# Edge scores of a graph layer: products turned onto feature partitions, positive part by the scalar engine, feature sum by 32-bit one-column products on TensorE

## Chip, core and metric

One core of a Trainium2 chip runs the whole program. The metric is the device time of one launch in microseconds (us). The kernel before was timed three times, and one more execution was profiled.

## What is computed

A graph has 3125 nodes with 128 features and 103,125 directed edges. The first part of the program makes `y`, a node table, by three hops over a count matrix of edges, a product and a layer normalisation. The second part is an attention over edges, cut here to what matters:

```
edge_feat = concat([x[src], x[tgt]], axis=1)      # x is y here
h   = relu(edge_feat @ W1 + b1)                   # W1: 256 x 128
w   = sigmoid(h @ W2 + b2)[:, 0]                  # W2: 128 x 1
agg = segment_sum(w[:, None] * x[src], tgt)
out = layernorm(x + agg) * gamma + beta           # then + x, and layernorm again
```

Since `edge_feat @ W1` is a row of `P = y @ W1[:128]` chosen by the source plus a row of `Q = y @ W1[128:] + b1` chosen by the target, the kernel tables `P` and `Q` for all nodes and only picks rows for each edge. A score `z` is the positive part of such a sum, multiplied by `W2` and added over 128 features.

## The kernel before

**Two kinds of edge work.** Targets are in blocks of 128 nodes. The edges to the first 14 blocks are handled as 116 *batches* of 4 tiles of 128 edges. Their source rows (`P` and `y`, each split in a high and a low 16-bit half) are gathered from HBM by GpSimd into `G`, one tile a gather (L891), 464 gathers in all. `G` holds 32 tiles, and the gather for a tile may start once PE has finished with the batch eight before (`agg_psum`, L1802). The edges to the last 11 blocks (`DENSE`) are handled as 143 *units* (`TOTAL`), each a pair of buckets of slots, without a gather: one-hot matrices in `turned_hot` pick rows out of tables in SBUF.

**The order of steps** is written out by hand. `STEPS` is 148, with at most one batch and at most one unit in each; `batch_at` spreads the 116 batches over the steps, and unit u is fetched at step u + 3 (`LEAD`). Each engine runs its part of each step in a fixed order and waits on semaphores.

**A batch, before.** PE (`scored`) adds the gathered source rows into `bank[0..1]` with the identity as weights (L1783, 2 products of 512 columns), then the target rows through a one-hot of 32 rows (L1787, 8 products of 128 columns). Edges are on partitions. DVE (`scores`, L1346) takes the positive part, multiplies by `W2` and accumulates over the 128 features, once for each tile, which gives `zs`. ACT makes two sigmoids of it (L2082, L2083), DVE splits the weight in two 16-bit halves (L1357) and spreads it over a target one-hot (L1363), and two steps later PE (`sums`, L1802, 12 products of 20 columns) adds the weighted `y` rows into `bank[2]`, from where DVE adds them to `aggT` (L1375).

**A unit, before.** PE (`fetch_pair`) makes the score sums in `bank[5]` (L1826, L1827, L1828: 12 products of 128 columns), then the `y` rows in `bank[3..4]` (L1835, 4 of 256 columns). DVE (`score_pair`, L1412) takes the positive part times `W2` over all 512 columns; ACT sums each of 4 tiles over its features (L2104), and makes two sigmoids (L2110, L2111). DVE splits and spreads the weights (L1421, L1428), and PE (`sum_pair`, L1848, 4 of 256 columns) adds the weighted rows into `bank[7]` two steps after the fetch. ACT copies the `y` rows out of PSUM (`copy_rows`, L2093). After each 13 units `fold_parts` (L1859) folds the block's parts with 4 products in 32 bits, 11 times in all. `turn_pair` (L1396) builds the one-hots.

After the last step PE turns `aggT` (L1895), and two rounds of layer normalisation in groups of blocks end the program (L2137 and others). Ahead of the hops, `hop0` on DVE (L1242) starts after a wait for the weights' loads.

Of the kernel before, what the change touches and what calls it, by code (L numbers as in the profile page):

```python
# [5 lines left out]
def gnn_kernel(nc, x, src, dst, w0, w1, b1, w2, b2, gamma, beta, out):  # L6
# [3 lines left out]
    ET = mybir.EngineType  # L10

    P = 128
# [23 lines left out]
    X_MAX, X_MIN = 16.0, 1.0 / 16  # L36
    GROUP = 4
# [26 lines left out]
    STEPS = TOTAL + LEAD + 2  # L64
    assert BUCKETS % 2 == 0 and UNITS >= 13 and BATCHES_POOLED <= STEPS and UNITS * 8 <= P
# [3 lines left out]
    for b in range(BATCHES_POOLED):  # L69
        batch_at[b * STEPS // BATCHES_POOLED] = b  # L70

# [15 lines left out]
    with ctx:  # L87
# [58 lines left out]
        turned_hot = [carve(region, taken, [8 * P], f16) for _ in range(2)]  # L146
        slots_here = [carve(region, taken, [8 * P], f16) for _ in range(3)]
        hot = [carve(region, taken, [2, HD, 2], f16) for _ in range(2)]
        hot_weights = [carve(region, taken, [4, HD, 2], f16) for _ in range(2)]
        hot_end = taken[0]  # L150
        y_rows = [carve(region, taken, [2, 4 * D], f16) for _ in range(3)]
        att = carve(region, taken, [DENSE, D])
        terms = [carve(region, taken, [4, D]) for _ in range(2)]
        q_pair = [carve(region, taken, [2, D], f16) for _ in range(2)]
        pair_z = [carve(region, taken, [4]) for _ in range(2)]
        pair_w = [carve(region, taken, [4]) for _ in range(2)]
        pair_split = [carve(region, taken, [2, 2, 2], f16) for _ in range(2)]
# [41 lines left out]
        base = {k: sb(f"base{k}", [1, NBAT + 4], i32) for k in (0, 2)}  # L199
# [16 lines left out]
        b2s = sb("b2s", [P, 1], f32)  # L216

# [78 lines left out]
        PQ = [sb(f"PQ{i}", [P, 2 * D], f32) for i in range(2)]  # L296
        Ps = [PQ[i][:, 0:D] for i in range(2)]
        Qs = [PQ[i][:, D:2 * D] for i in range(2)]
        q16 = [sb(f"q16{i}", [P, 2, D], f16) for i in range(2)]
        first_targets = sb("first_targets", [P, 1], f32)  # L300
        tiles_before = sb("tiles_before", [P, 1], f32)
        spare = t1 + t2
        unused = [PQ[i // 2][:, i % 2 * D:(i % 2 + 1) * D] for i in range(4)]
# [3 lines left out]
        wsplit = [sb(f"wsplit{i}", [P, TPB, 2], f16) for i in range(2)]  # L307
        ohW = [sb(f"ohW{i}", [P, TPB, 2, JW], f16) for i in range(2)]
# [7 lines left out]
        excess = sb("excess", [P, 7], f32)  # L316
# [67 lines left out]
        z_ready = sem("z_ready")  # L384
# [32 lines left out]
        pair_weights_split = sem("pair_weights_split")  # L417
        turned_ready = sem("turned_ready")
        pair_psum = sem("pair_psum")
        pair_z_ready = sem("pair_z_ready")  # L420
        pair_summed = sem("pair_summed")
        pair_w_ready = sem("pair_w_ready")
# [140 lines left out]
        def _(sp):  # L563
# [21 lines left out]
            for i, a in enumerate((b1, w2.rearrange("k o -> (k o)"), gamma, beta)):  # L585
                sp.dma_start(vec[:, i, :], a.rearrange("(o k) -> o k", o=1).broadcast_to([P, D]))\
                  .then_inc(w_loaded, 16)
            sp.dma_start(b2s[:, :], b2.rearrange("(o k) -> o k", o=1).broadcast_to([P, 1]))\
# [350 lines left out]
        def _(dve):  # L939
# [373 lines left out]
            dve.wait_ge(w_loaded, 16 * 7)  # L1313
# [11 lines left out]
            link = chained(dve, "prep", 11, 1)  # L1325
# [15 lines left out]
            def scores(n, p, q):  # L1341
                b = n * BPS + q
                m = tiles_of(b)
                dve.wait_ge(s_psum, b + 1)
                for i in range(m):
                    z = nc.vector.scalar_tensor_tensor(  # L1346
                        out=spare[i][:, :], in0=bank[q % 2][:, i * P:(i + 1) * P], scalar=0.0, in1=vec[:, W2, :],
                        op0=ALU.max, op1=ALU.mult, accum_out=zs[q % 2][:, i:i + 1])
                z.then_inc(z_ready, 1)
                dve.wait_ge(z_ready, b + 1)  # L1350

            def split_weights(b):
                q = b % BPS
                dve.wait_ge(w_ready, b + 1)
                if b >= 2:
                    dve.wait_ge(agg_psum, b - 1)
                nc.vector.tensor_tensor(wsplit[q % 2][:, :, 1], ws[q % 2][:, :], wsplit[q % 2][:, :, 0], ALU.subtract)\  # L1357
                  .then_inc(weights_split, 1)

            def spread_weights(b):  # L1360
                n, q = divmod(b, BPS)
                dve.wait_ge(weights_split, b + 1)
                nc.vector.tensor_tensor(  # L1363
                    ohW[q % 2][:, :, :, :],
                    ohJ[n % 2][:, q * TPB:(q + 1) * TPB, :].unsqueeze(2).broadcast_to([P, TPB, 2, JW]),
                    wsplit[q % 2][:, :, :].unsqueeze(3).broadcast_to([P, TPB, 2, JW]), ALU.mult).then_inc(ohw_ready, 1)
# [24 lines left out]
            def turn_pair(u):  # L1391
                dve.wait_ge(slots_loaded[u % 3], 16 * (u // 3 + 1))
                if u >= 2:
                    dve.wait_ge(rows_psum, 2 * (u - 1))
                for a in range(2):
                    z = nc.vector.tensor_scalar(turned_hot[u % 2][:, a * 4 * P:(a + 1) * 4 * P],  # L1396
                                                slots_here[u % 3][:, a * 4 * P:(a + 1) * 4 * P],
                                                row_no[:, a:a + 1], None, ALU.is_equal)
# [9 lines left out]
            def score_pair(u):  # L1408
                dve.wait_ge(pair_psum, u + 1)
                if u >= 2:  # L1410
                    dve.wait_ge(pair_w_ready, u - 1)
                nc.vector.scalar_tensor_tensor(  # L1412
                    out=terms[u % 2][:, :, :], in0=bank[5][:, :].rearrange("p (a k) -> p a k", k=D), scalar=0.0,
                    in1=vec[:, W2:W2 + 1, :].broadcast_to([P, 4, D]), op0=ALU.max, op1=ALU.mult)\
                    .then_inc(pair_z_ready, 1)

            def split_pair(u):
                dve.wait_ge(pair_w_ready, u + 1)
                if u >= 2:
                    dve.wait_ge(bucket_summed, u - 1)  # L1420
                nc.vector.tensor_tensor(  # L1421
                    pair_split[u % 2][:, :, 1, :], pair_w[u % 2][:, :].rearrange("p (a t) -> p a t", t=2),
                    pair_split[u % 2][:, :, 0, :], ALU.subtract).then_inc(pair_weights_split, 1)

            def weigh_pair(u):
                dve.wait_ge(pair_weights_split, u + 1)
                dve.wait_ge(hot_ready, u + 1)
                nc.vector.tensor_tensor(  # L1428
                    hot_weights[u % 2][:, :, :, :].rearrange("p (b a) r t -> p b a r t", a=2),
                    hot[u % 2][:, :, :, :].unsqueeze(2).broadcast_to([P, 2, 2, HD, 2]),  # L1430
                    pair_split[u % 2][:, :, :, :].unsqueeze(3).broadcast_to([P, 2, 2, HD, 2]),
                    ALU.mult).then_inc(hot_weighed, 1)

            def take_block(i):
                dve.wait_ge(parts_folded, i + 1)
                nc.vector.tensor_tensor(att[:, i, :], bank[6][:, 0:D], ys[:, FIRST_BLOCK + i, :], ALU.add)\
                    .then_inc(att_taken, 1)

            def attend(s, b, first):
                u = s - LEAD  # L1440
                if b is not None and b >= 1:
                    split_weights(b - 1)
                if 0 <= u - 2 < TOTAL:
                    split_pair(u - 2)
                if b is not None and b >= 1:
                    spread_weights(b - 1)
                if 0 <= u - 2 < TOTAL:
                    weigh_pair(u - 2)
                if 0 <= u - 1 < TOTAL:
                    score_pair(u - 1)  # L1450
                if 0 <= u + 1 < TOTAL:
                    turn_pair(u + 1)
# [748 lines left out]
```

## Time and profile before

| | |
|---|---|
| median of 3 runs | 1213.19 us (1212.52 to 1214.37) |
| profiled execution, its own time | 1213.79 us |
| its span, first to last instruction | 1212.0 us |
| granted TensorE clock, mean over the span | 0.921 |
| busy: PE, DVE, ACT, GpSimd | 916.1, 977.9, 666.0, 659.2 us |
| instructions | 32,758 |

A run's time is 1.8 us longer than its span. Busy time of PE holds modelled ends of pipelined products, so the pitch from one start to the next tells more of its load than a product's own duration. PEld is the load of weights, which overlaps products. A granted clock of 1.00 is 2.4 GHz, and 0.50 is 1.2 GHz.

### The profile page before, as it was taken

Reading aid. Unit: us, or ns where it says so; the run is one execution under the profiler, and the core shown is the slowest. Engines: PE = TensorE matmul, PEld = TensorE weight load, DVE = VectorE, ACT = ScalarE, POOL = GpSimd, SP = SyncE. Lnnn points to the kernel's source line nnn. Section 1 sums busy time; section 2 is a strip of 40 time slices with the busy share of each in tenths; the row PEclk is TensorE's granted clock in tenths of the full one; section 3 lists DMA queues with packets and bytes.
Section 4 is the critical chain, followed back from the end, with each engine's and each line's share of the span. In section 5 each row is a group of like instructions: output and inputs, shape, how many; then the busy total and the mean of one; then the engine's idle time right before and its main releaser. Section 6 shows DMA issues by size and latency. Waiting matters only on the chain.

```text
span 1212.0 us, 32758 instructions
## 1 busy us (share of the span) xinstructions
PE 916.1 (76%) x9885; PEld 732.5 (60%) x9886; DVE 977.9 (81%) x3477; ACT 666.0 (55%) x2508; POOL 659.2 (54%) x789
## 2 busy tenths in 40 slices
PE   3766666678889989995587777787787787787760
PEld 2666656557777878784355655665565565565650
DVE  7988888789999878883487887788788787787876
ACT  6555555631100002222277778778778787777865
POOL 2000000036766435766777777777777777777731
PEclk9999999989999999998589989889889889888975
DMA  3000000000000001111666656666666666666611
GB/s 95 1 0 0 0 0 0 1 2 2 2 2 2 3 1 33 41 48 56 189 182 181 198 174 196 189 189 188 191 180 201 174 199 179 196 183 195 186 46 54
DMA packets 77263, 120.07 MB, mean 99 GB/s; under 512 B 20488, under 2 KB 39484, under 8 KB 77116
## 3 DMA queue, kind: packets, MB, share of 16 engines
q0 software_dynamic: 22272, 60.85, 17.2%
q1 hardware_dynamic: 54844, 57.44, 15.9%
q8 instruction: 71, 1.16, 0.4%
q14 instruction: 76, 0.62, 0.2%
HBM read 111.41 MB, written 6.81 MB: 98 GB/s over the span
## 4 chain that ended last, share of the span: by engine, by line
POOL 31%; DVE 25%; PE 21%; issue 15%; DMA 4%; ACT 3%; DVEq 1%; POOLq 0%; SPq 0%; ACTq 0%
POOL region L891 30%; PE bank L1748 6%; DVE stage L997 5%; PE bank L1633 4%; DMA region<-src_split,region 4%; PE bank L1635 2%; PE bank L1709 2%; DVE stage L1160 2%; DVE aggT L997 2%; DVE aggT L1180 1%; DVE t L1248 1%; ACT region L1952 1%; DVE stage L1173 1%; DVE U L1257 1%; PE bank L1787 1%
## 5 line engine op out<-in xcount | busy, mean ns | idle before, releaser
L891 POOL DMA_INDIRECT region<-src_split,region x464 | 448.7, 967 | 141.3 <-issue 138.3
L1748 PE MATMUL bank<-U,region 128*128 128x256 f16 (+1 forms) x1875 | 234.4, 275 | 4.6 <-DVE U L1137 2.7
L2104 ACT ACTIVATE PQ<-region 128x128 f32<-128x128 f32 x572 | 169.7, 298 | 72.5 <-DVE region L1412 70.9
L1748 PEld LDWEIGHTS bank<-U,region 128*128 128x128 fp8e4 x1875 | 178.3, 98 | 36.1 <-DVE U L1137 3.2
L1988 ACT CAST region<-bank 128x500 f32 x202 | 119.7, 593 | 92.3 <-PE bank L1635 68.5
L2093 ACT CAST region<-bank 128x512 f16<-128x512 f32 x286 | 150.4, 575 | 12.6 <-PE bank L1835 12.3
L1346 DVE SCALAR_TENSOR_TENSOR t<-bank,vec 128x128 f32<-128x128 f32 x464 | 106.3, 283 | 58.0 <-PE bank L1787 57.5
L1826 PE MATMUL bank<-xs,region 128*128 128x128 f16 x572 | 116.6, 235 | 40.7 <-DVE region L1412 38.1
L1783 PE MATMUL bank<-region,ident 128*128 128x512 f16 x232 | 75.4, 409 | 94.3 <-DMA region<-src_split,region 94.0
L1633 PE MATMUL bank<-stage 128*128 128x175 f16 x544 | 92.9, 256 | 48.7 <-DVE aggT L997 25.4
L1828 PE MATMUL bank<-region 128*128 128x128 f16 x572 | 117.8, 237 | 0.0
L1827 PE MATMUL bank<-xs,region 128*128 128x128 f16 x572 | 117.7, 237 | 0.0
L745 POOL MEMSET region<- 128x1875 uint8 x1 | 1.7, 1660 | 212.7 <-ACT region L1988 212.7
L2104 ACT ACTIVATION_READ_ACCUMULATOR PQ<-region 128x1 f32 x572 | 107.1, 187 | 0.0
L781 POOL TENSOR_TENSOR aggT<-stage 128x520 f16<-128x520 f16 x44 | 62.1, 1430 | 72.6 <-DVE stage L1157 72.6
L1848 PE MATMUL bank<-region 128*128 128x256 f16 x572 | 96.3, 296 | 6.9 <-ACT stage L2099 6.1
L1412 DVE SCALAR_TENSOR_TENSOR region<-bank,vec 128x512 f32<-128x512 f32 x143 | 97.5, 682 | 0.5 <-PE bank L1828 0.5
L1835 PE MATMUL bank<-U,region 128*128 128x256 f16 x572 | 97.2, 298 | 0.0
L1396 DVE TENSOR_SCALAR region<-region,stage 128x512 f16<-128x512 f16 x286 | 93.1, 366 | 1.9 <-PE bank L1835 0.9
L1826 PEld LDWEIGHTS bank<-xs,region 128*128 128x128 f16 x572 | 60.3, 105 | 51.7 <-issue 50.8
L1633 PEld LDWEIGHTS bank<-stage 128*128 128x128 f16 x544 | 55.3, 102 | 58.1 <-issue 54.4
L1635 PE MATMUL bank<-stage 128*128 128x128 f16 x544 | 90.4, 228 | 0.0
(272 smaller groups left out, 2227.8 us busy)
## 6 DMA issues: line engine op xcount, KB each, us to landing
region<-slot_rows SPq DMA_DIRECT2D x143, 256.0 KB
region<-src_split,region POOLq DMA_INDIRECT x464
region<-in_dst_dram SPq DMA_DIRECT2D x116, 64.0 KB
region<-tgt_split SPq DMA_DIRECT2D x116, 16.0 KB
src_split<-U SPq DMA_DIRECT2D x25, 64.0 KB, 1.5
src_split<-xs SPq DMA_DIRECT2D x25, 64.0 KB, 1.5
tgt_split<-q SPq DMA_DIRECT2D x25, 64.0 KB, 1.6
slot_rows<-aggT SPq DMA_DIRECT2D x88, 3.2 KB
```

What stands on the lines that cost most here:

```text
L891: nc.gpsimd.indirect_dma_start(out=G[:, p * TPS + i, :], out_offset=None, in_=src_split, in_offset=bass.IndirectOffsetOnAxis(ap=listed[n % ...
L1346: z = nc.vector.scalar_tensor_tensor(out=spare[i][:, :], in0=bank[q % 2][:, i * P:(i + 1) * P], scalar=0.0, in1=vec[:, W2, :], op0=ALU.max ...
L1412: nc.vector.scalar_tensor_tensor(out=terms[u % 2][:, :, :], in0=bank[5][:, :].rearrange("p (a k) -> p a k", k=D), scalar=0.0, in1=vec[:, W ...
L1633: nc.tensor.matmul(window[:, :, bass.ds(to, TW)], L[h][:, a, :, t], M[h][:, a, :, t], start=begin and k == 0, stop=k == TPB - 1, skip_grou ...
L1635: z = nc.tensor.matmul(bank[4][:, 0:P], H[h][:, a, :, t], L[h][:, a, :, t], start=begin and k == 0, stop=end and k == TPB - 1)
L1748: z = nc.tensor.matmul(bank[2 * (k % 2) + p][:, 0:width], count[:, h, b * P:(b + 1) * P], U[k % 2][:, h, 0:width], start=h == 0, stop=h == ...
L1826: nc.tensor.matmul(to, here, p_table[:, h, 0:D], start=True, stop=False)
L1827: nc.tensor.matmul(to, here, p_table[:, h, D:2 * D], start=False, stop=False)
L1828: z = nc.tensor.matmul(to, turned_hot[u % 2][:, (4 + i) * P:(5 + i) * P], q_pair[at % 2][:, i % 2, :], start=False, stop=True)
L1988: nc.scalar.copy(count_bytes[:, :, bass.ds(first[q], JW)], bank[q][:, 0:CODES].rearrange("p (h j) -> p h j", j=JW)).then_inc(count_copied, 1)
L2093: nc.scalar.copy(y_rows[u % 3][:, a, :], bank[3 + a][:, :]).then_inc(rows_copied, 1)
L2104: z = nc.scalar.activation(unused[i][:, :], terms[u % 2][:, i, :], ACT.Identity, accum_out=pair_z[u % 2][:, i:i + 1])
```

## The change

All edge scores are made with features on partitions and edges on columns. For a batch, the target rows `qwin` become the weights and the one-hot `ohT` streams (2 products of 512 columns, 32 rows), and each gathered tile becomes the weights for the identity (8 products of 128 columns). For a unit, the tables and `q_pair` become the weights (6 products of 256 columns in place of 12 of 128). ACT takes the positive part of all 512 columns into SBUF in 32 bits (`batch_relu`, `pair_relu`), and PE adds over the features with `relu` as 128x128 weights and a column `signs` as the moving operand (`add_features`, 4 products for a batch and 4 for a unit, each of one column, in 32 bits). The absolute value of `W2` is multiplied into `W1` and `b1` ahead of the hops on DVE, and its sign stays as `signs`. Both sigmoids read a step's scores of batch and unit together from `bank[6]`. DVE's `scores` and `score_pair` and ACT's sums over features go. The order is one step deeper: sums lag their batch by 3 steps and their unit by 3, `STEPS` is 149, the batches lie in the first 146, and `turned_hot`, `hot_weights`, `ohW` and `y_rows` have one buffer more each. `fold_parts` uses `bank[2]`, and the verdict moves by a few steps. The core of the diff:

```diff
-    STEPS = TOTAL + LEAD + 2
+    STEPS = TOTAL + LEAD + 3
-        batch_at[b * STEPS // BATCHES_POOLED] = b
+        batch_at[b * (STEPS - 3) // BATCHES_POOLED] = b
+    FOLD_STEP = UNITS + 4 + LEAD
...  DVE, ahead of hop0
+            link = chained(dve, "prep", 11, 4)
+            nc.vector.tensor_scalar(w2_column[:, 1:2], w2_column[:, 0:1], 0.0, -2.0, ALU.is_lt, ALU.mult)
+            link(nc.vector.tensor_scalar(v[:, :], vec[:, W2, :], 0.0, -2.0, ALU.is_lt, ALU.mult))
+            nc.vector.tensor_scalar(signs[:, :], w2_column[:, 1:2], 1.0, None, ALU.add)
+            link(nc.vector.tensor_scalar(x3T[:, :], v[:, :], 1.0, None, ALU.add))
+            link(nc.vector.tensor_tensor(yT[:, :], vec[:, W2, :], x3T[:, :], ALU.mult))
+            nc.vector.tensor_tensor(w1s[:, :, :], w1s[:, :, :],
+                                    yT[:, :].unsqueeze(1).broadcast_to([P, 2, D]), ALU.mult)
+            nc.vector.tensor_tensor(vec[:, B1, :], vec[:, B1, :], yT[:, :], ALU.mult)
+            nc.vector.tensor_reduce(excess[:, 7:8], yT[:, :], mybir.AxisListType.X, ALU.max)
+            link(nc.vector.tensor_copy(vec[:, W2, :], x3T[:, :]))
...  PE, scored
+                for half in range(2):
+                    nc.tensor.matmul(bank[q % 2][:, 0:m * P], qwin[p][q * QR:(q + 1) * QR, half * D:(half + 1) * D],
+                                     ohT[p][q * QR:(q + 1) * QR, 0:m * P], start=half == 0, stop=False)
                 pe.wait_ge(gathered[p * BPS + q], 32 * (n - p) + 16 * m)
-                for half in range(2):
-                    nc.tensor.matmul(bank[q % 2][:, 0:m * P].rearrange("p (t k) -> p t k", k=P), ident16[:, :],
-                                     G[:, first:first + m, half * D:(half + 1) * D], start=half == 0, stop=False)
                 for i in range(m):
                     for half in range(2):
                         z = nc.tensor.matmul(bank[q % 2][:, i * P:(i + 1) * P],
-                                             ohT[p][q * QR:(q + 1) * QR, i * P:(i + 1) * P],
-                                             qwin[p][q * QR:(q + 1) * QR, half * D:(half + 1) * D],
+                                             G[:, first + i, half * D:(half + 1) * D], ident16[:, :],
                                              start=False, stop=i == m - 1 and half == 1)
...
+            def add_features(s):
+                b, u = batch_at[s], unit_at(s)
+                if b is not None:
+                    pe.wait_ge(batch_lifted, b + 1)
+                if u is not None:
+                    pe.wait_ge(pair_lifted, u + 1)
+                if scored_steps(s) > 1:
+                    pe.wait_ge(w_ready, scored_steps(s) - 1)
+                for kind, k in ((BATCH, b), (UNIT_OF_SLOTS, u)):
+                    if k is None:
+                        continue
+                    for i in range(TPB):
+                        to = bank[6][:, kind * TPB + i:kind * TPB + i + 1]
+                        z = nc.tensor.matmul(to, relu[kind][k % 2][:, i * P:(i + 1) * P], signs[:, :],
+                                             start=True, stop=True)
+                z.then_inc(z_psum, 1)
...  PE, order of a step
                     scored(b // BPS, b // BPS % 2, b % BPS)
-                    if b >= 2:
-                        sums((b - 2) // BPS, (b - 2) // BPS % 2, (b - 2) % BPS)
                 if 0 <= u < TOTAL:
                     fetch_pair(u)
-                if 0 <= u - 2 < TOTAL:
-                    sum_pair(u - 2)
+                if s:
+                    add_features(s - 1)
+                if 0 <= u - 3 < TOTAL:
+                    sum_pair(u - 3)
+                if b is not None and b >= 3:
+                    sums((b - 3) // BPS, (b - 3) // BPS % 2, (b - 3) % BPS, blocks_folded(s - 1))
...  ACT
+            def batch_relu(b):
+                act.wait_ge(s_psum, b + 1)
+                if b >= 2:
+                    act.wait_ge(z_psum, scored_steps(batch_at.index(b - 2)))
+                nc.scalar.activation(relu[BATCH][b % 2][:, :], bank[b % 2][:, :], ACT.Relu).then_inc(batch_lifted, 1)
+            def pair_relu(u):
+                act.wait_ge(pair_psum, u + 1)
+                if u >= 2:
+                    act.wait_ge(z_psum, scored_steps(u - 2 + LEAD))
+                nc.scalar.activation(relu[UNIT_OF_SLOTS][u % 2][:, :], bank[5][:, :], ACT.Relu)\
+                  .then_inc(pair_lifted, 1)
...  ACT, order of a step
                 if b is not None:
-                    sigmoids(b // BPS, b // BPS % 2, b % BPS)
+                    batch_relu(b)
+                if 0 <= u < TOTAL:
+                    pair_relu(u)
+                    copy_rows(u)
+                if s and (batch_at[s - 1] is not None or unit_at(s - 1) is not None):
+                    sigmoids(s - 1)
```

## Rows read from the trace of the kernel before

**Rows 1.** Busy time by stretch; the last three columns are granted clock, DMA share, GB/s.
```profile
573.00:1172.00 599.00, 463.61 (x5502) 347.69 (x5502) 465.01 (x2231) 446.54 (x1985) 448.63 (x464) 0.88 0.62 183
590.00:1160.00 570.00, 450.62 (x5380) 339.28 (x5380) 455.20 (x2178) 438.06 (x1954) 433.44 (x449) 0.90 0.63 186
```
**Rows 2.** Timeline of GpSimd: the first gather and the last.
```profile
572.96 1.26 POOL L891 DMA_INDIRECT region<-src_split,region  x1 [0.19 <-issue]
...
1161.81 0.95 POOL L891 DMA_INDIRECT region<-src_split,region  x1 [0.30 <-issue]
```
**Rows 3.** Waits from 560 us on: us in total, times, longest.
```profile
POOL region L891 <- PE bank L1802: 3.0, 10, 0.3
...
PE bank L1783 <- DMA region<-src_split,region: 94.0, 51, 14.2
PE bank L1826 <- DVE region L1412: 38.1, 48, 2.0
```
**Rows 4.** Timeline of PE, one step with a batch: start, us.
```profile
808.34 0.59 PE L1783 MATMUL bank<-region,ident 128*128 128x512 f16 x2
...
809.41 0.46 PE L1802 MATMUL bank<-ohW,region 128*128 128x20 f16 x12
809.73 0.22 PE L1826 MATMUL bank<-xs,region 128*128 128x128 f16 x1
...
810.39 0.60 PE L1835 MATMUL bank<-U,region 128*128 128x256 f16 x4
810.83 0.60 PE L1848 MATMUL bank<-region 128*128 128x256 f16 x4
811.27 0.38 PE L1783 MATMUL bank<-region,ident 128*128 128x512 f16 x1
```
**Rows 5.** Groups of weight loads by form: busy us, mean ns of one.
```profile
L1826 PEld LDWEIGHTS bank<-xs,region 128*128 128x128 f16 x572 | 60.3, 105 | 51.7 <-issue 50.8
L1859 PEld LDWEIGHTS bank<-stage 128*128 128x128 f32 x88 | 11.5, 204 | 0.1
L1690 PEld LDWEIGHTS bank<-w1s,yT 128*128 128x128 f32 x50 | 7.6, 190 | 1.6 <-ACT yT L2049 1.1 <-issue 0.2
L1882 PEld LDWEIGHTS bank<-verdict_sums,one 128*1 128x1 f32 x2 | 0.1, 80 | 0.4 <-issue 0.4
```
**Rows 6.** Timeline of weight loads: one fold in 32 bits.
```profile
670.57 0.97 PEld L1859 LDWEIGHTS bank<-stage 128*128 128x128 f32 x8
```
**Rows 7.** Groups on ACT and DVE that the change touches or resembles.
```profile
L2104 ACT ACTIVATE PQ<-region 128x128 f32<-128x128 f32 x572 | 169.7, 298 | 72.5 <-DVE region L1412 70.9 <-issue 0.6
L2093 ACT CAST region<-bank 128x512 f16<-128x512 f32 x278 | 146.2, 575 | 12.3 <-PE bank L1835 12.1
L2111 ACT ACTIVATE region<-region,b2s 128x4 f16<-128x4 f32 x143 | 40.3, 281 | 0.0
L2099 ACT COPY stage<-bank 128x512 f32<-128x512 f32 x10 | 5.6, 563 | 0.0
L1412 DVE SCALAR_TENSOR_TENSOR region<-bank,vec 128x512 f32<-128x512 f32 x139 | 94.8, 682 | 0.5 <-PE bank L1828 0.5
```
**Rows 8.** Timeline of DVE ahead of the first hop's results.
```profile
256.95 0.29 DVE L1242 TENSOR_TENSOR t<-bank,t 128x128 f32<-128x128 f32 x1 [2.92 <-ACT irt L2012]
```
**Rows 9.** Timeline of PE: the fourth batch, and the end of the stage.
```profile
595.71 1.01 PE L1783 MATMUL bank<-region,ident 128*128 128x512 f16 x2 [3.21 <-DMA region<-src_split,region]
...
1169.59 0.47 PE L1802 MATMUL bank<-ohW,region 128*128 128x20 f16 x12 [0.47 <-DVE aggT L1375]
1169.91 2.05 PE L1859 MATMUL bank<-stage 128*128 128x128 f32 x8
```
**Rows 10.** Busy time by stretch around one wait of PE, columns as in Rows 1.
```profile
778.00:780.00 2.00, 0.16 (x2) 0.00 (x0) 2.00 (x8) 0.77 (x3) 1.39 (x3) 1.00 0.76 216
...
782.00:784.00 2.00, 2.00 (x29) 1.80 (x28) 1.38 (x11) 0.47 (x2) 1.39 (x3) 0.50 0.83 233
...
788.00:790.00 2.00, 2.00 (x36) 1.47 (x34) 2.00 (x11) 1.74 (x10) 1.39 (x3) 1.00 0.70 222
```

More of the change, by code:

```diff
@@ L69, in gnn_kernel, with unit_at, scored_steps, batches_until @@
     for b in range(BATCHES_POOLED):
-        batch_at[b * STEPS // BATCHES_POOLED] = b
+        batch_at[b * (STEPS - 3) // BATCHES_POOLED] = b
+    def unit_at(s):
+        return s - LEAD if 0 <= s - LEAD < TOTAL else None
+    def scored_steps(s):
+        return sum(batch_at[k] is not None or unit_at(k) is not None for k in range(s + 1))
+    def batches_until(s):
+        return sum(b is not None for b in batch_at[0:max(s + 1, 0)])
+    def units_until(s):
+        return min(max(s + 1 - LEAD, 0), TOTAL)
+    FOLD_STEP = UNITS + 4 + LEAD
+    def batches_summed(s):
+        return max(batches_until(s) - 3, 0) if s < STEPS else BATCHES_POOLED
+    def blocks_folded(s):
+        return sum(due(k, FOLD_STEP, UNITS, DENSE - 1) is not None for k in range(s + 1))
+    def columns_at(s):
+        return 0 if batch_at[s] is not None else TPB, TPB if unit_at(s) is None else 2 * TPB
     def due(at, first, every, end):
@@ L295, in gnn_kernel @@
         mv = sb("mv", [P, 4], f32)
-        PQ = [sb(f"PQ{i}", [P, 2 * D], f32) for i in range(2)]
+        PQ_words = sb("PQ", [P, 4 * D], f32)
+        PQ = [PQ_words[:, i * 2 * D:(i + 1) * 2 * D] for i in range(2)]
         Ps = [PQ[i][:, 0:D] for i in range(2)]
         Qs = [PQ[i][:, D:2 * D] for i in range(2)]
+        relu[BATCH][0] = PQ_words
         q16 = [sb(f"q16{i}", [P, 2, D], f16) for i in range(2)]
@@ L1510, in _ @@
                 b = batch_at[s]
-                if b is not None and b % BPS == 0:
-                    first = load_four(ET.DVE, base[2], b // BPS, N)
-                attend(s, b, None if b is None else first[b % BPS])
-            last_firsts = [dve.value_load(base[2][0:1, b + 2:b + 3], min_val=0, max_val=N)
-                           for b in (BATCHES_POOLED - 2, BATCHES_POOLED - 1)]
-            split_weights(BATCHES_POOLED - 1)
-            spread_weights(BATCHES_POOLED - 1)
-            for b, first_target in zip((BATCHES_POOLED - 2, BATCHES_POOLED - 1), last_firsts):
+                after = None if s == 0 or batch_at[s - 1] is None else batch_at[s - 1] + 1
+                if after is not None and after % BPS == 0:
+                    first = load_four(ET.DVE, base[4], after // BPS, N)
+                attend(s, b, after, None if first is None else first[(after or 0) % BPS])
+            last_firsts = [dve.value_load(base[4][0:1, b + 4:b + 5], min_val=0, max_val=N)
+                           for b in range(BATCHES_POOLED - 3, BATCHES_POOLED)]
+            for b, first_target in zip(range(BATCHES_POOLED - 3, BATCHES_POOLED), last_firsts):
                 add_sums(b, b % BPS, first_target)
@@ L1798, in sums @@
                     pe.wait_ge(agg_added, b)
+                if taken:
+                    pe.wait_ge(att_taken, taken)
                 for i in range(m):
@@ L1858, in fold_parts @@
                     for a in range(2):
-                        z = nc.tensor.matmul(bank[6][:, 0:D], fold[:, (1 - half) * HD:(1 - half) * HD + P],
+                        z = nc.tensor.matmul(bank[2][:, P:2 * P], fold[:, (1 - half) * HD:(1 - half) * HD + P],
                                              att_parts[:, (2 * half + a) * D:(2 * half + a + 1) * D],
@@ L2122, in _ @@
                 if b is not None:
-                    sigmoids(b // BPS, b // BPS % 2, b % BPS)
+                    batch_relu(b)
+                if 0 <= u < TOTAL:
+                    pair_relu(u)
+                    copy_rows(u)
+                if s and (batch_at[s - 1] is not None or unit_at(s - 1) is not None):
+                    sigmoids(s - 1)
             copy_parts(DENSE - 1)
```

252 lines of the change are left out of this document (108 added, 144 removed).

## The prediction

> **What bounds the kernel now.** I read the page first, then busy time by stretch, the waits, and the timelines of GpSimd and PE. The change lies almost wholly in the stage of edges, from the first gather at 573 us to the end of the last fold at 1172 us [rows 1, 2, 9]; its first two numbers in [rows 1] are PE and weight loads, then DVE, ACT and GpSimd, and none of them is full. What sets the length is the pace of the gathers. A gather is 0.95 us of work behind 0.30 us of issue, a pitch of 1.25 us, and this goes on with next to no other wait: GpSimd waits for PE to free a buffer for 3.0 us in all [rows 2, 3]. The 464 gathers take 588.9 us from the first start to the last, or 1.27 us each, 5.09 us for a batch of four; at the bare pitch of 1.25 us they would take 579. PE in turn waits for gathered data 94 us, and for DVE's positive part 38 us [rows 3]. So there is cover under the gathers: work taken off DVE and ACT is worth nothing there, and work put on PE costs nothing until PE's own load reaches the gathers' 5.09 us for a batch.
>
> **PE's load now.** A step at full clock shows it [rows 4]. Start to start, the batch's part (L1783, L1787, L1802) takes 809.73 - 808.34 = 1.39 us, and the unit's part (the 12 products from L1826 on, L1835, L1848) takes 811.27 - 809.73 = 1.54 us. A fold is 8 records of products at a pitch of (0.97 - 0.19) / 7 = 0.111 us, so 0.89 us [rows 6]. The stage is 116 x 1.39 + 143 x 1.54 + 11 x 0.89 = 161 + 220 + 10 = 391 us at full clock. At the stage's granted 0.88 [rows 1] that is 445; with the waits of 94 and 38 us it is 577 of the 599 us, which says that the pitches are about right.
>
> **The change part by part.**
>
> *The turned products.* A batch streams 2 x 512 and 8 x 128 columns before and after, a unit 1536 and 1536. Nothing of this differs in load but which side is the weights. I take 0. It could gain the few hundredths of fewer instructions, or lose as much again where 32-row and 128-row weights follow each other; 0.05 us on 259 parts, either way 13 us.
>
> *The one-column products.* There are 4 for each of 116 batches and 143 units, 1036 in all. The trace has no such product, but it has each of its sides. A 32-bit product makes two records, each with a load of its own: the fold's 4 products are 8 loads, and the verdict's single product is 2 [rows 5, 6]. A load of 128 columns in 32 bits lasts 190 ns where undisturbed, against 80 ns for one column: 110 ns of loading behind a fixed latency. The same for 16 bits is 105 ns or less, so 25 ns of loading [rows 5]. The fold's pitch of 0.111 us is both its load and its stream of 128 columns, so it can't say which of the two sets it; the difference of 110 ns says that the load alone would. With one column to stream there is nothing to hide a load behind, and the price is the load: 0.111 us a record, 0.222 us a product. The low bound is the 16-bit pitch of 128x128 products, (810.39 - 809.73) / 12 = 0.055 us a record, 0.11 us a product. The high bound is loads that don't overlap at all, 0.190 us a record, 0.38 us a product. I take 0.222, since the 110 ns appear in two groups of [rows 5] with different streams (the fold's 128 columns and L1690's 256), so it isn't the stream that makes them long.
>
> The Trainium skill, "TensorE: Matmul & The Clock Gate", section "Weight-path perf modes", speaks against the change here: the fast weight load works for 128 weights of any type but 32 bits, and the section "LDWEIGHTS" gives columns / 1.2 ns for an ordinary load, 107 ns for 128. By it an estimate is 1024 x 2 x 107 = 219 us; by the 16-bit row, as if the fast load held, it would be 1024 x 0.11 = 113 us and PE would stay under the gathers. The rows of 32-bit loads are on the side of the rule.
>
> *PE's load after.* A batch step has 1.39 + 1.54 + 8 x 0.222 = 4.71 us, a step with a unit alone 1.54 + 0.89 = 2.43. There are 143 / 116 = 1.23 units for a batch, so a batch needs 1.39 + 0.89 + 1.23 x 2.43 = 5.27 us of PE. The gathers give one each 5.09. PE becomes the bound, by little in steady state; but the stretches in which it waited for data, and the first batches, can't be made up any more. I therefore sum from where units begin. The first three batches have no unit beside them and are still paced by gathers; the fourth batch's products begin at 595.71 [rows 9], and it is at step 3 before and after. From there PE has 113 x 1.39 + 143 x 1.54 + 11 x 0.89 + 1024 x 0.222 = 157 + 220 + 10 + 227 = 614 us of work without a gap. This ends at 1210, where the last fold now ends at 1172: +38 us.
>
> *The end of the stage.* After the last fetch there are now three `sums` in a row, each behind DVE's addition of the one before; such a one costs 0.47 us of wait and 0.47 us of work [rows 9], so one more and the scalar engine's positive part and sigmoid of the last step are about +2 us. The fourth batch begins at the low clock (two products of 512 columns in 1.01 us against 0.59 [rows 4, 9]). After another wait PE needed the time from 781 to 788 us to be back at the high one [rows 10]; half of such 7 us is lost, and I add 4 us.
>
> *ACT and DVE.* ACT gets two activations of 512 columns, nearest to L2099's 563 ns, and loses 4 x (298 + 187 ns, overlapping) for a unit and one pair of sigmoids in a step. Its load in a batch step is 2 x 0.56 + 2 x 0.575 + 2 x 0.28 = 2.83 us [rows 7], under PE's 4.71. It is hidden, and if it were not it would cost at most its tail: the sigmoids of a step wait for PE's one-column products and end about 0.85 us later (two of 0.28 and the wait), while PE has `sum_pair`, `sums` (0.44 and 0.32 us [rows 4]), and then `scored` and `fetch_pair` of the next step before it asks for them. With that cover gone it would be about 0.6 us in 146 steps, 88 us. DVE loses 0.68 us a unit [rows 7] and four scores a batch, and PE's wait of 38 us for it goes [rows 3]; both are worth nothing once PE has no free time.
>
> *Preparation on DVE.* Nine small operations of 0.15 to 0.4 us, about 2.2 us with their links, go where DVE stands idle for 2.92 us ahead of `hop0` [rows 8]. 0 on the path; 2.2 us if that wait went. One DMA of 128 words more, early, 0. The deeper buffers and the moved verdict cost nothing that another engine waits for.
>
> **Sum.** 38 + 2 + 4 = +44 us on the profiled execution's 1213.79 gives 1257.8. The median shown lies 0.6 us under that execution, so I say 1257.
>
> **The clock.** In the stage the granted clock is 0.90 now [rows 1]. It falls after a wait of PE: from 778 to 781 us PE did next to nothing, from 781 to 786 it ran at 0.50, and by 788 it was back at 1.00, being busy throughout [rows 10]. After the change such waits should go, since the gathers run ahead of PE, and I sum at 1.00. But 1.78 us of each step is then one-column products, of which no row says whether they hold the clock. If the stage kept 0.90, 614 becomes 682, and the time 1326 us.
>
> The Trainium skill, "TensorE: Matmul & The Clock Gate", section "HAM oscillation", tells of the same pattern, bursts between waits for DMA that start cold each time. By it, a PE that doesn't wait any more runs at 2.4 GHz, the sum as I made it.
>
> **The rivals.**
>
> 1. *PE bound at full clock*, as summed: 1257 us, with its own range of 1240 to 1285. Chance 0.66.
> 2. *PE bound and the clock falls too*, as one-column products don't hold it: 0.90 gives 1326 us. For it speaks that nothing streams in them; against it that the rows show a fall only after PE stood still. Chance 0.14.
> 3. *Not slower: the gathers stay the bound*, because a one-column product costs less than it seems. The place is the load of `relu`; the point from which it decides is (576 - 387) / 1024 = 0.18 us a product, where 576 us is the time from 595.7 to 1172 and 387 the other work. Under it, all that is left is the 3.0 us that GpSimd waits now, and +2 to +3 at the end: 1210 to 1216. For it is that no row shows a one-column product; against it the 110 ns. Chance 0.11.
> 4. *A chain between PE and ACT decides*: PE stands in `add_features` until the positive part or the sigmoids of the step before are done. The 0.6 us a step worked out above on top gives about 1345. The extra step of lag speaks against it. Chance 0.06.
> 5. *Loads one after the other*, 0.38 us a product: 1024 x 0.16 = 164 us more, 1421. Against it are L1802's 12 loads in 0.32 us [rows 4]. Chance 0.03.
>
> **How the numbers follow.** I predict 1257 us. The range is 1225 to 1328: its low end is a product of 0.19 us, just above the point at which the gathers take over, and its high end is the case of the clock. Outside lie case 3 and most of cases 4 and 5, nearly 0.2. A measurement of this kernel can tell about 0.2% from no change. Faster by more than that: 0.05, the lower part of case 3 with gains of the turned products; within it 0.05; slower 0.90.
>
> **What the profile after would show.** The gathers no longer at a pitch of 1.25 us, with waits for L1802's successor of some 35 us; PE's wait for gathered data (94 us) down to some 20 us, nearly all in the first batches; the one-column products as 2072 records at a pitch of 0.11 us; a batch step of 4.7 us; the granted clock of the stage near 1.00; DVE with less work and more idle time. I am wrong if the pitch of those records is near 0.05 us, if ACT ends PE's waits in most steps, or if the clock stays at 0.9 or below.

## The result, and the profile after

The changed kernel takes 1819.28 us (median of 9 runs, 1815.86 to 1827.02) against 1212.69 (10 runs, 1211.93 to 1214.97): 1.501 times as long, interval 1.4986 to 1.5036. The prediction was 1257 us with a range of 1225 to 1328. The direction was right, and the size was wrong by a factor of nearly fourteen: 607 us more, not 44.

Busy time by stretch in the changed kernel, from the first gather to the last fold, the same from 596 us on, and around 616 us; columns as in [rows 1]:

```profile
573.00:1773.10 1200.10, 1054.00 (x6716) 818.74 (x6716) 259.61 (x1048) 365.59 (x875) 443.00 (x465) 0.55 0.31 91
596.00:1773.10 1177.10, 1043.74 (x6666) 812.26 (x6666) 253.52 (x1021) 361.68 (x867) 425.37 (x447) 0.55 0.31 90
...
612.00:614.00 2.00, 2.00 (x24) 1.86 (x23) 1.18 (x4) 1.25 (x3) 1.70 (x2) 1.00 0.41 115
614.00:616.00 2.00, 1.89 (x17) 1.58 (x17) 0.07 (x1) 1.34 (x4) 1.39 (x3) 1.00 0.68 211
616.00:618.00 2.00, 0.25 (x10) 0.28 (x11) 1.57 (x7) 0.00 (x0) 1.58 (x2) 0.81 0.45 133
618.00:620.00 2.00, 2.00 (x20) 1.14 (x17) 0.00 (x0) 0.00 (x0) 1.51 (x2) 0.50 0.74 162
```

The stage of edges is 1200 us in place of 599 [rows 1], and all of the difference is there. Its granted clock is 0.55 in place of 0.88: PE is at the low level nearly throughout. DVE fell from 465 to 260 us busy and ACT from 447 to 366, as the change means to, and it is worth nothing.

The waits from 596 us on (us in total, times, longest), where [rows 3] has those of before, from 560 us on:

```profile
POOL region L917 <- PE bank L1829: 587.0, 104, 13.2
...
PE bank L1829 <- issue: 93.9, 64, 2.0
PE bank L1829 <- DVE aggT L1403: 27.1, 16, 2.0
PE bank L1888 <- DVE aggT L1403: 8.5, 7, 1.4
...
PE bank L1794 <- DMA region<-src_split,region: 1.3, 1, 1.3
```

GpSimd, which set the pace, now waits 587 us for PE's `sums` (L1829), and PE waits 1.3 us for gathered data where it waited 73.9 from 596 us on before. Instead there is a wait that the kernel before did not have: PE stands ahead of `sums` 80 times, 1.5 us in the mean and 2.0 at the longest, 121 us in these two rows. The profile names no releaser for most of it ("issue"). The timeline of that place, all engines but GpSimd, shows what it waits for:

```profile
613.58 0.95 PE L1814 MATMUL bank<-signs,PQ 128*128 128x1 f32 x8
...
614.40 1.03 PE L1814 MATMUL bank<-signs,region 128*128 128x1 f32 x8
...
615.29 0.60 PE L1877 MATMUL bank<-region 128*128 128x256 f16 x4
615.47 0.27 ACT L2131 ACTIVATE region<-bank,b2s 128x8 f32<-128x8 f32 x1 [0.56 <-PE bank L1814]
615.63 0.26 ACT L2132 ACTIVATE region<-bank,b2s 128x8 f16<-128x8 f32 x1
615.92 0.17 DVE L1381 TENSOR_TENSOR region<-region 128x8 f16<-128x8 f32 x1 [2.75 <-ACT region L2132]
616.13 0.32 DVE L1390 TENSOR_TENSOR ohW<-region 128x160 f16<-128x160 f16 x1
616.37 0.42 DVE L1440 TENSOR_TENSOR region<-region 128x512 f16<-128x512 f16 x1
616.71 0.61 DVE L1424 TENSOR_SCALAR region<-region,stage 128x512 f16<-128x512 f16 x2
617.23 0.28 DVE L1431 TENSOR_TENSOR region<-stage 128x256 f16<-128x256 f16 x1
...
617.43 0.17 DVE L1403 TENSOR_TENSOR aggT<-bank,aggT 128x20 f32 x1
...
617.75 0.47 PE L1829 MATMUL bank<-ohW,region 128*128 128x20 f16 x12 [1.86 <-DVE aggT L1403]
```

PE may not start the `sums` of a batch before DVE has added those of the batch before (`agg_added`, L1403). In the new order that addition comes behind all other work of DVE's step on batch and unit, and DVE's step begins with a wait for the sigmoids of the scores that PE has only just summed over features. So PE's one-column products, ACT's sigmoids, five kinds of work on DVE and the addition follow each other, and PE waits at the end of it, with nothing but `sum_pair` (L1877) to do meanwhile. Before the change DVE's split waited for sigmoids of scores that PE had finished a step earlier, and the rows show no wait of this kind that PE had.

The first line gives the loads that the prediction was about (L1814; minimum, median and maximum ns of one, where the median is at the low clock), the others are from the timeline of loads and give their pitch at either level:

```profile
L1814 PEld LDWEIGHTS bank<-signs,region x1608: 190/333/338, 591.7 to 1765.6; 128*128 128x128 f32 x179
...
613.48 0.97 PEld L1814 LDWEIGHTS bank<-signs,PQ 128*128 128x128 f32 x8
...
621.86 3.53 PEld L1814 LDWEIGHTS bank<-signs,region 128*128 128x128 f32 x16
```

Eight loads in 0.97 us are the 0.111 us a record of the prediction, by the same reckoning as in [rows 6]; sixteen in 3.53 us are 0.213 us a record at the low clock. 2072 records are there (1608 in this line and 464 with `PQ`), as predicted. Three things were then open: whether one-column products bring the clock down, whether the new wait does it, and what each costs.

### The profile page after: what moved, and what is told of

It reads as the page before. It is cut to its first block, busy times and chain, and to the rows that moved or that the text cites. A ratio compares the mean times of both kernels' runs of the same rounds, so it can differ in the third digit from the quotient of the medians.

```text
span 1813.2 us, 32830 instructions
## 1 busy us (share of the span) xinstructions
PE 1508.3 (83%) x11099; PEld 1204.8 (66%) x11100; DVE 774.5 (43%) x2303; ACT 584.0 (32%) x1397; POOL 652.9 (36%) x789
## 4 chain that ended last, share of the span: by engine, by line
PE 66%; DVE 19%; issue 9%; ACT 3%; POOL 2%; DVEq 1%; DMA 0%; POOLq 0%; SPq 0%; ACTq 0%
PE bank L1814 20%; PE bank L1852 6%; PE bank L1864 6%; PE bank L1794 6%; PE bank L1789 6%; PE bank L1755 5%; PE bank L1855 3%; DVE stage L1023 3%; PE bank L1877 3%; PE bank L1640 3%; PE bank L1829 3%; PE bank L1642 2%; PE bank L1716 1%; DVE stage L1186 1%; DVE ohW L1390 1%
## 5 line engine op out<-in xcount | busy, mean ns | idle before, releaser
L1814 PEld LDWEIGHTS bank<-signs,region 128*128 128x128 f32 x1608 | 324.5, 303 | 5.2 <-issue 0.2
L1814 PE MATMUL bank<-signs,region 128*128 128x1 f32 x1608 | 316.6, 323 | 0.0
L1829 PE MATMUL bank<-ohW,region 128*128 128x20 f16 x1392 | 55.6, 179 | 124.9 <-issue 93.9
L1829 PEld LDWEIGHTS bank<-ohW,region 128*128 128x128 f16 x1392 | 50.9, 105 | 159.4 <-issue 155.8
L1794 PEld LDWEIGHTS bank<-ident,region 128*128 128x128 f16 x928 | 85.0, 134 | 96.5 <-issue 87.9
L1852 PE MATMUL bank<-region,xs 128*128 128x256 f16 x572 | 144.4, 403 | 0.0
L2121 ACT ACTIVATE region<-bank 128x512 f32<-128x512 f32 x143 | 85.4, 597 | 171.3 <-PE bank L1855 170.7
L1877 PE MATMUL bank<-region 128*128 128x256 f16 x572 | 130.6, 377 | 0.0
L1789 PE MATMUL bank<-region 32*128 32x512 f16 x232 | 113.5, 588 | 13.5 <-DVE region L1409 13.5
L1794 PE MATMUL bank<-ident,region 128*128 128x128 f16 x928 | 114.6, 298 | 5.0 <-DMA region<-src_split,region 4.9
L1864 PEld LDWEIGHTS bank<-U,region 128*128 128x128 f16 x572 | 81.8, 143 | 34.5
L1814 PEld LDWEIGHTS bank<-signs,PQ 128*128 128x128 f32 x464 | 96.6, 306 | 3.2
```

The lines of the kernel that those rows point to most:

```text
L1789: nc.tensor.matmul(bank[q % 2][:, 0:m * P], qwin[p][q * QR:(q + 1) * QR, half * D:(half + 1) * D], ohT[p][q * QR:(q + 1) * QR, 0:m * P], s ...
L1794: z = nc.tensor.matmul(bank[q % 2][:, i * P:(i + 1) * P], G[:, first + i, half * D:(half + 1) * D], ident16[:, :], start=False, stop=i == ...
L1814: z = nc.tensor.matmul(to, relu[kind][k % 2][:, i * P:(i + 1) * P], signs[:, :], start=True, stop=True)
L1829: z = nc.tensor.matmul(bank[2][:, 0:JW], G[:, tile, (2 + y_half) * D:(3 + y_half) * D], ohW[b % 3][:, i // 2, w_half, i % 2, :], start=i = ...
L1852: nc.tensor.matmul(bank[5][:, a * 2 * P:(a + 1) * 2 * P], p_table[:, h, half * D:(half + 1) * D], turned_hot[u % 3][:, a * 2 * P:(a + 1) * ...
L1864: z = nc.tensor.matmul(bank[3 + a][:, t * 2 * D:(t + 1) * 2 * D], turned_hot[u % 3][:, (2 * a + t) * P:(2 * a + t + 1) * P], y_table[:, so ...
```

## The experiments

Times of experiments are of one run, where no interval is given. They were made on two chips: the kernel before took 1211 to 1212 us on one (addition first, 128 columns, both edits, 16 bits, and the last run with one column), and a median of 1215 us on the other (all the rest), so times across the two carry some 4 us. "Stage" is from 596 us, the fourth batch, to the last fold.

**DVE's addition first.** `add_sums` moves from the end of DVE's step to its start.

```diff
             def attend(s, b, after, first):
                 u = s - LEAD
+                if after is not None and after >= 4:
+                    add_sums(after - 4, after % BPS, first)
                 if s and (batch_at[s - 1] is not None or unit_at(s - 1) is not None):
                     split_weights(s - 1)
...
-                if after is not None and after >= 4:
-                    add_sums(after - 4, after % BPS, first)
```

> DVE adds a batch's sums at the start of its step, ahead of the split of weights, so PE's sums no longer wait behind the sigmoids and DVE's chain of the same step. Theory 1 (one-column products don't hold the clock, whatever waits there are): PE's waits of about 125 us in the stage go, but the clock of the stage stays at 0.6 or below; at 0.55 the 614 us of work take 1116 us, total about 1750. Theory 2 (the 2 us stall behind the one-column products is what lowers the clock): clock above 0.9, total about 1260 to 1330.

1470.06 us. The wait is gone but for nine of 2 us (17 us, for L1449), and the stage's clock is 0.73: neither theory alone. Moving one misplaced instruction gives 349 us, of which the wait itself was about 120.

**128 columns in place of one.** The product over features streams the same sign 128 times; the extra columns are overwritten by the next product or never read.

```diff
-                        to = bank[6][:, kind * TPB + i:kind * TPB + i + 1]
-                        z = nc.tensor.matmul(to, relu[kind][k % 2][:, i * P:(i + 1) * P], signs[:, :],
+                        to = bank[6][:, kind * TPB + i:kind * TPB + i + 128]
+                        z = nc.tensor.matmul(to, relu[kind][k % 2][:, i * P:(i + 1) * P], signs[:, 0:1].broadcast_to([P, 128]),
```

> Each 32-bit product over the features streams 128 equal columns in place of one; same loads of weights, same stall. The pitch of a record is 0.111 us at full clock either way. Theory 1 (the clock falls since a one-column product streams nothing): clock of the stage rises to about 0.8 to 0.9, as stalls of 2 us are left; total 1400 to 1500, faster than with one column though more is streamed. Theory 2 (only the stall matters): clock stays near 0.55 and the total near 1820.

1459.77 us. The stage from 596 us on:

```profile
596.00:1418.00 822.00, 656.46 (x6666) 550.47 (x6666) 255.77 (x1023) 357.85 (x867) 429.92 (x447) 0.97 0.45 129
```

The clock is 0.97, above the 0.8 to 0.9 expected. The wait is still there (PE waits 148 us for DVE's addition in `sums`). PE streams 128 times as many columns in these products and the kernel is 359 us faster. So it isn't the idle time alone that keeps the clock down.

**Both edits.**

> Both edits. If clock and stall are the two causes that the prediction lacked, PE works without a gap at full clock and its own sum of 614 us from the fourth batch on is right: about 1257 us, granted clock of the stage 0.95 or more. If the pitch of 32-bit products in a chain were the cause, it stays above 1400.

1292.08 us where 1257 was expected, clock 0.97. PE's longest waits from 596 us on:

```profile
PE bank L1829 <- DVE region L1449: 17.9, 9, 2.1
PE bank L1829 <- issue: 1.4, 2, 1.0
```

What is left is the same pattern in `take_block` (L1449), by which DVE takes a folded block out of `bank[2]` late in its step.

**The positive part and the signs in 16 bits.** `relu` and `signs` become f16, which rounds the scores' terms; otherwise the changed kernel as it is.

```diff
-        relu = [[None, carve(region, taken, [TPB * P])], [carve(region, taken, [TPB * P]) for _ in range(2)]]
+        relu = [[None, carve(region, taken, [TPB * P], f16)], [carve(region, taken, [TPB * P], f16) for _ in range(2)]]
-        signs = sb("signs", [P, 1], f32)
+        signs = sb("signs", [P, 1], f16)
...
-        relu[BATCH][0] = PQ_words
+        relu[BATCH][0] = PQ_words[:, 0:2 * D].bitcast(f16)
```

> The positive part and the signs in 16 bits (the computation is rounded there): one record a product and the quick load, about 0.03 us in place of 0.222 us a product, so 31 us in place of 230 of PE. The stall stays. Theory 1: with little time in one-column products the clock is near that of before, 0.85 to 0.9; the stall of about 1.5 us a step lies in PE's free time; the gathers set the pace, total 1215 to 1260. Theory 2 (the stall lowers the clock): 0.6 to 0.75 and total 1350 or more.

1415.78 us. The stage from 596 us on:

```profile
596.00:1373.90 777.90, 580.83 (x5638) 402.52 (x5638) 257.96 (x1020) 346.80 (x867) 426.61 (x446) 0.75 0.47 136
```

A product is one record, with a load of 95 ns at the least. Half the records and most of the time in one-column products are gone, and the clock is still 0.75, with 182 us of PE's waits for DVE in `sums`, 3.0 us at the longest. The theory of the one-column products alone falls here; its time of at most 1260 was far off. The wait has a part in the clock: the same kernel without it, below, has 0.86. But it doesn't hold the clock down whatever stands beside it, as the run with 128 columns waits as often and has 0.97. What the 1036 one-column products in 16 bits still add to the effect of the wait isn't shown.

**One part of the change alone, in the kernel before.** 1020 idle 32-bit products (the expectation says 1028; the trace has 2040 records), with `w1s` as weights and results that the units' products overwrite, 4 or 8 ahead of each unit's products.

```diff
                 if u:
                     pe.wait_ge(pair_z_ready, u)
+                for i in range(4 if batch_at[u + LEAD] is None else 8):
+                    nc.tensor.matmul(bank[5][:, 0:1], w1s[:, 0, :], w1s[:, 1, 0:1], start=True, stop=True)
                 for i in range(4):
```

> The kernel before, with 1028 idle 32-bit one-column products (w1s as weights, results overwritten) ahead of the units' products, 8 in a step with a batch and 4 in one without; nothing else is changed. Theory 1 (one-column products lower the clock in any order of work): granted clock of the stage from 0.88 down to 0.6 to 0.75, total 1400 to 1550. Theory 2 (they only cost their loads, 228 us at full clock, into free time of 190 us): clock near 0.9, total 1250 to 1300.

1468.43 us, clock of the stage 0.73, with PE busy 827 of 831 us.

**The same with 128 columns** (`0:128` in both places).

> The same with 128 columns streamed in each of the added products: same loads, same count. Theory 1: the clock of the stage is 0.93 or more and the total 1250 to 1310, less than with one column. Theory 2: same as with one column.

1280.50 us, clock of the stage 0.99. Against the 1215 us of the kernel before on that chip, the same loads in the same number cost 65 us with a stream and 253 without one. So neither the new order of work nor the rest of the change is needed for the effect.

**Both waits taken away, 128 columns.** `take_block` also moves to the start of DVE's step, right after `add_sums` (the diff is against the run with both edits).

```diff
+                i = due(s, FOLD_STEP + 1, UNITS, DENSE - 1)
+                if i is not None:
+                    take_block(i)
                 if s and (batch_at[s - 1] is not None or unit_at(s - 1) is not None):
                     split_weights(s - 1)
...
-                i = due(s, FOLD_STEP + 1, UNITS, DENSE - 1)
-                if i is not None:
-                    take_block(i)
```

> As the run with early sums and 128 streamed columns, and DVE also takes a folded block at the start of its step, ahead of the split. PE's ten waits of about 2 us for that (18 us) go: 1292 less 18 gives 1274. If the prediction's sum is right but for its two missed causes, the stage from the fourth batch on takes the 614 us of work at a clock of 0.97.

1260.32 us, 32 less than the 1292 before it, where 18 were expected; the two are from different chips. Here is the whole stage, four us in it, and one step of PE's timeline:

```profile
596.00:1218.60 622.60, 617.40 (x6666) 537.69 (x6666) 258.55 (x1021) 357.88 (x867) 437.29 (x448) 0.99 0.59 170
...
808.00:812.00 4.00, 4.00 (x48) 3.44 (x47) 1.71 (x7) 2.37 (x6) 3.09 (x4) 1.00 0.58 164
...
902.06 0.60 PE L1789 MATMUL bank<-region 32*128 32x512 f16 x2
902.59 0.62 PE L1794 MATMUL bank<-ident,region 128*128 128x128 f16 x8
903.05 0.60 PE L1852 MATMUL bank<-region,xs 128*128 128x256 f16 x4
...
904.14 1.06 PE L1814 MATMUL bank<-signs,PQ 128*128 128x128 f32 x8
905.04 1.05 PE L1814 MATMUL bank<-signs,region 128*128 128x128 f32 x8
905.93 0.60 PE L1877 MATMUL bank<-region 128*128 128x256 f16 x4
...
906.75 0.60 PE L1789 MATMUL bank<-region 32*128 32x512 f16 x2
```

From 596 to the last fold it takes 622.6 us, of which PE is busy 617; the prediction had 614 of work, and 620 with its 4 us for the cold start and 2 for the end. A step with a batch takes 906.75 - 902.06 = 4.69 us against 4.71 predicted, and its 16 records 905.93 - 904.14 = 1.79 us against 1.78.

**Both waits taken away, one column**, the changed kernel otherwise.

> The changed kernel in 32 bits with one column, with DVE's sums and the folded block both at the start of its step, so that PE has next to no wait left in the stage. Theory 1 (one-column products lower the clock by themselves): clock of the stage 0.70 to 0.80, total 1400 to 1470. Theory 2 (the nine waits of 2 us that the run with early sums still had start each fall): clock above 0.9 and total near the 1260 of the run with 128 columns.

1393.26 us, just under the 1400 to 1470 expected; the clock is in its range. The stage, and some stretches of it:

```profile
596.00:1351.00 755.00, 753.06 (x6665) 631.02 (x6666) 258.56 (x1022) 360.15 (x867) 436.05 (x447) 0.78 0.49 140
...
804.00:808.00 4.00, 4.00 (x49) 3.76 (x48) 2.44 (x9) 2.19 (x7) 3.09 (x4) 1.00 0.51 160
808.00:812.00 4.00, 4.00 (x27) 2.92 (x25) 1.77 (x6) 2.26 (x6) 3.01 (x4) 0.65 0.56 168
812.00:816.00 4.00, 4.00 (x33) 2.82 (x33) 1.43 (x6) 1.12 (x4) 0.94 (x1) 0.50 0.38 120
...
824.00:828.00 4.00, 4.00 (x31) 3.40 (x29) 0.00 (x0) 2.16 (x4) 2.83 (x3) 0.71 0.63 164
828.00:832.00 4.00, 4.00 (x49) 3.40 (x48) 1.84 (x8) 1.42 (x4) 1.60 (x2) 1.00 0.28 80
```

PE is busy 753 of 755 us, with no wait to speak of, and yet the clock falls from 1.00 to 0.50 in the middle of full work and comes back later. Against the run with 128 columns, which has the same loads and the same order, only the stream is missing. The clock falls with one-column products and no wait, and it costs 133 us here.

The four kernels make a square (us):

| | 128 columns | one column |
|---|---|---|
| PE doesn't wait for DVE | 1260 | 1393 |
| PE waits as in the change | 1460 | 1819 |

The 1260 is from another chip than the 1393 and the 1460, which leaves the differences good to some 4 us. The column alone is +133, the wait alone +200, and both together +559: 226 us come only from the two in company. They aren't longer waits. From 596 us on PE is idle 133 us with both (1177.1 - 1043.7) and 166 us with the wait alone (822.0 - 656.5), but busy 1044 us against 656, at a clock of 0.55 against 0.97. What comes of the company is time at the low clock. Why the clock falls so much more often there is not shown.

**Is there a version that beats the kernel before?** 16 bits and DVE's addition first:

> The changed kernel with DVE's sums at the start of its step and the positive part in 16 bits (rounded there). PE's work is about 391 + 31 us at full clock, without the stall. The gathers set the pace again: 1205 to 1220 us, clock of the stage near 0.88. If another chain between PE, ACT and DVE is left in the new order, it is above 1240.

1223.27 us, ratio to before 1.0059, interval 1.0042 to 1.0076: slower by 0.6%, and 3 us above the 1205 to 1220 expected. The clock of the stage is 0.86. The gathers set the pace again, PE waits for data 82 us, and GpSimd 4.3 us for PE. With `take_block` moved as well:

> The run with early sums and 16 bits, and the block taken at the start of the step. There the gathers set the pace and PE's waits of 22 us lie partly in free time: 1218 to 1224, at most 5 us faster than the 1223 before it. If the tail of the deeper order is what is left, it stays above the kernel before by 5 us or more.

1221.43 us, ratio 1.0056, interval 1.0029 to 1.0082. And with the batches spread over 148 steps, as before the change (`STEPS - 1` in place of `STEPS - 3` in `batch_at`):

> The same with the 116 batches spread over 148 steps in place of 146, as before the change, so that fewer steps of units are left when the last gather lands. If the longer tail is the cause of what is left, 2 to 6 us faster than with 146; if the same, the cause lies elsewhere. To beat the kernel before it has to be under 1213.

1219.86 us, ratio 1.0034, interval 1.0020 to 1.0048. The last gather and the end of the stage on PE's timeline in this kernel, which answer to [rows 2] and [rows 9]:

```profile
1166.41 0.95 POOL L917 DMA_INDIRECT region<-src_split,region  x1 [0.30 <-issue]
...
1172.17 0.45 PE L1829 MATMUL bank<-ohW,region 128*128 128x20 f16 x12
1174.32 0.45 PE L1829 MATMUL bank<-ohW,region 128*128 128x20 f16 x12 [1.70 <-issue]
1175.19 0.47 PE L1829 MATMUL bank<-ohW,region 128*128 128x20 f16 x12 [0.42 <-issue]
1176.04 2.08 PE L1888 MATMUL bank<-stage 128*128 128x128 f32 x8 [0.37 <-DVE aggT L1403]
```

The last fold starts at 1176.04 in place of 1169.91, 6.1 us later. Only 1.5 us of it is the deeper order's tail of three sums in a row, each behind an addition: from the last gather to the last fold it is 9.6 us here and 8.1 before. The last gather itself comes 4.6 us later (1166.41 against 1161.81), 2.1 of them since the first one does (575.0 against 573.0) and 2.5 since the 464 gathers take a little longer. With the batches in 146 steps the way from the last gather to the last fold is 14.7 us (1167.93 to 1182.67) in the trace of the kernel with `take_block` moved, so the spread shortens the end by 5 us in this pair. The medians of the last two kernels differ by only 1.6 us, less than the 2 to 6 expected, with ranges that overlap, so its gain in time isn't settled. None of the three beats the kernel before. With the gathers as the bound, work taken off DVE has nothing to give.

## Why the prediction was wrong

*What bounds the kernel, and PE's load: right.* The gathers were the bound, and the changed kernel waits for PE. The price of 0.222 us a 32-bit one-column product from loads of 190 and 80 ns [rows 5] was exact at full clock (8 records in 0.97 us). The sum of 614 us of work, 620 with the cold start and the end, was met once clock and wait were out of the way (622.6 us), and the whole time too: 1260 measured where 1257 was predicted. That is the time of another kernel, with 128 columns and two parts of DVE's step moved, and shows that the load was sized well; it doesn't make the forecast right. The loads of the changed kernel last 190 ns at the least in 32 bits, and 95 ns in the run with 16. The Trainium skill, "TensorE: Matmul & The Clock Gate", section "Weight-path perf modes", keeps the fast load from 32-bit weights, and the traces agree.

*The first step that failed is the chain between PE, ACT and DVE.* The prediction took "DVE loses 0.68 us a unit" as the whole of DVE's part, followed ACT's sigmoids only to PE's next `add_features`, and called the cover good; its fourth rival put a wait there, in `add_features`, at 0.6 us a step. PE never waits there. It waits in `sums`, for an addition that stands in DVE's queue behind the split, which waits for ACT, which waits for PE's products of the same step. I had listed what is ahead in ACT's queue, but not what is queued behind the first wait of DVE's step. With 128 columns, so that the clock stays high, the addition's place costs 168 us (1460 against 1292) and that of `take_block` the rest of 200 (1460 against 1260). Rival 4 thus had a wait of the right kind at the wrong place and 88 us for it.

*The second is the clock.* The prediction summed at 1.00 since waits for data would go, and gave 0.14 to a fall, priced at the 0.90 that the stage had before. The case was real and the price far too low: 0.78 with one-column products alone, 0.55 with the wait. It was also taken as a case beside the wait, and no rival had the two together, which is where the measured time lies. The fault was to take a clock level from a stage whose work was another. The bound at hand was the low level itself, an estimate: 614 us at 0.50 are 1228, and 596 + 1228 + 42 is about 1870 us. That should have been the top of the range, as no row excluded it. With PE next to never waiting, the stage was granted 0.99 with 128 columns, and 0.78 with one (PE busy 753 of 755 us). The Trainium skill, "TensorE: Matmul & The Clock Gate", section "HAM oscillation", puts the falls down to gaps in which PE waits; the run with 128 columns agrees with that, and the run with one column does not.

*The other steps.* Preparation on DVE lies in the idle time ahead of `hop0`, as predicted: that time shrank from 2.92 us [rows 8] to 0.99 in the trace after, and `hop0` starts 0.1 us later. The first gather starts at 574.0 in that trace against 573.0 before, and at 572.8 to 575.2 in other traces with the same preparation, so nothing more can be read from it. The turned products cost nothing that can be seen: the batch step of 4.69 us in the run with 128 columns is what the prediction had. The tail was priced at +2 us; the trace with 16 bits and the old spread shows +1.5, those with the batches in 146 steps more. Rival 3, that the gathers stay the bound, came true only with 16-bit products and the addition first (1223 us, above its 1210 to 1216).

## What to carry to other kernels

When an order of steps is made one deeper, follow each engine's queue from its first wait to its last instruction, and ask of each instruction behind that wait who needs it: a cheap addition behind a late wait cost 349 us here. Count the busy time of TensorE that streams columns apart from the time that only loads weights: here the clock fell with one-column products while the engine was full, and their neighbours paid for it too. A range for such work should reach to all of it at the low clock. And before work is moved from one engine to another, look at which one sets the pace: here neither DVE nor ACT did.

## What was not expected of the hardware

That TensorE's granted clock falls from 1.00 to 0.50 in a stretch in which the engine is busy in every slice (804 to 816 us above), and that streaming 128 columns nobody needs, at the same pitch of 0.111 us a record, makes a kernel 133 us faster, or 359 us where there is a wait beside it. And that the two causes together cost 226 us more than one and the other.
